# Moving six of sixteen mixing units of a decoder layer into its tail loop

### What does this kernel compute?

```python
def _L0_attn_ref(x, ...):
    ...
    attn = (1.0 - LAMBDA_INIT) * _rms(attn, g2)
    attn = attn.reshape(b, s_len, E)
    attn = _rms(attn, g3) + attn
    h = jax.nn.gelu(jnp.einsum('bse,fe->bsf', attn, W1), approximate=False)
    out = jnp.einsum('bsf,ef->bse', h, W2) + attn
    return out
...
x = x + _L0_attn_ref(_layernorm(x), ...)
x = x + _L0_xattn_ref(_layernorm(x), ctx_512, ...)
x = x + _L0_ffn_ref(_layernorm(x), ...)
# in the ffn, for each of 8 experts e, gate = count * val_sum:
#   inter = h @ wi.T + bi + (h @ lora_A[e].T) @ lora_B[e].T
#   out  += gate[..., None] * (relu(inter) @ wo.T + bo)
```

### What was edited?

Mixing of units 0 to 9 stays ahead of the loop; units 10 to 15 are mixed inside the loop's steps 3 to 9, a step being one turn of the loop. Those six units use one PSUM bank (bank 1, which the router also uses) for all of turn, hidden product and mixing. The loop is entered at step 3 instead of 2, and the cross-attention of units 0 to 2 and the first part of unit 0's experts are written out between mixing units 5 to 9. The last two head units' norms (and their stores) move partly into the loop. The buffers of the mixing inputs go from two to three deep, and the residual with `x` is added in place. The bias row, which was 16 plain float products with a spread operand of 128 x 128, becomes 8 x 3 split products with a broadcast column. The core of the diff:

```diff
+        TURNED, HIDDEN, MIXED, LONE = 6, 7, 2, 1
+        LATE = 10
+        AHEAD = 7
+        FILLED = 3
+        DEEPEST = UNITS - AHEAD + 1
...
+        def turned_bank(u):
+            return bank[LONE if u.index >= LATE else TURNED]
...
             def turn_attn(u):
...
+                if u.index >= LATE:
+                    pe.wait_ge(f_top1, nth(u, 1, -AHEAD - 1))
+                    pe.wait_ge(m_yd, nth(u, 1, 0))
+                turn(turned_bank(u), m_w[:, u.index % 3]).then_inc(m_turned, 1)
...
             def bias_product(u):
-                pe.wait_ge(s_bwide, 1)
+                pe.wait_ge(s_bwide, 2)
                 for f in range(FT):
-                    for part in range(2):
-                        ins = pe.matmul(bank[7][:, 0:D], spread[:, f, :], woT[part][:, f, :].bitcast(F32),
-                                        start=f == 0 and part == 0, stop=f == FT - 1 and part == 1)
+                    ins = product(pe, bank[BIAS][:, 0:D], lambda p: bicr[p][:, f:f + 1].broadcast_to([P, P]),
+                                  lambda p: woT[p][:, f, :], f == 0, f == FT - 1)
...
             def adapters_in(u):
...
+                if isinstance(u.index, int) and LATE <= u.index + AHEAD + 1 < UNITS:
+                    pe.wait_ge(m_yd, nth(u, 1, AHEAD + 2))
...
-            go(15, mixed)
-            pe.wait_ge(m_yd, UNITS)
...
-            over_units(pe, UNITS, [(4, fed(1)), (1, scores), (3, first(1)), (3, first(2)), (0, turn_context), (2, turn_f),
+            over_units(pe, UNITS, [(4, fed(1)), (1, scores), (1 - AHEAD, late(mixed)), (3, but_first(first(1))), (3, but_first(first(2))), (0, turn_context),
...
+                                   (1, crossed), (3, first(3)), (-AHEAD, turn_attn), (4, fed(3)), (0, queries), (2, first(0)),
+                                   (-AHEAD, hidden), (3, adapted(3)), (3, second(2)), (3, fed(0)), (3, second(3)),
+                                   (2, turn_masks)], FILLED, DEEPEST)
...
-            over_units(act, UNITS, [(4, high(1)), (4, relu(3)), (4, high(2)), (2, bias_copied), (2, f_normalise), (3, f_adhigh),
+            over_units(act, UNITS, [(4, high(1)), (4, relu(3)), (4, high(2)), (1 - AHEAD, late(m_gelus)), (2, f_normalise), (3, f_adhigh),
                                     (4, high(3)), (1, c_exps), (2, f_split), (0, c_context), (3, relu(0)), (3, relu(1)), (1, c_psplit),
```

More of the change, by code:

```diff
@@ L87, in landed, with over_units @@
     return u.turn * (16 * dmas) + 16 * dmas + loops * SLOT_FULL * dmas
-def over_units(eng, units, stages, first=0):
+def over_units(eng, units, stages, first, deepest):
     last = max(lag for lag, _ in stages)
-    deepest = 4 if last <= 2 and first <= 4 else 6
-    assert last + 2 <= deepest and units % 2 == 0
+    ahead = min(lag for lag, _ in stages)
+    assert last + 2 <= deepest and units % 2 == 0 and deepest % 2 == 0 and deepest - ahead >= units * (ahead < 0)
     def step(t, pair=None):
@@ L117, in go, with only @@
         emit(Unit(0, n, n))
+def only(n, emit):
+    return lambda u: emit(u) if u.index == n else None
 def over_all(units, stages, steps):
@@ L257, in decoder @@
             p_exp = sb("p_exp", [P, 2, 512], F32, a)
-            p_qk = sb("p_qk", [P, 2, 2 * KD, SW], F32, a)
-            p_v = sb("p_v", [P, 2, KD, SW], F32, a)
-        p_in = [sem(f"p_in{i}") for i in range(2)]
+        p_in = [sem(f"x_in_and_out{i}") for i in range(2)]
         p_stats, p_var, p_ved, p_rstd = sem("p_stats"), sem("p_var"), sem("p_var_eps"), sem("p_rstd")
@@ L288, in decoder @@
             below("mix", MIX, a)
-            m_w = sb("m_w", [P, 2, TT, D], F32, a)
-            m_x = sb("m_x", [P, 2, TT, D], F32, a)
-            m_xa = sb("m_xa", [P, 2, TT, D], F32, a)
-            m_aT = [pair(f"m_aT{i}", [P, KD, T], a) for i in range(2)]
[L293 to L298, removed]
+            brow = sb("brow", [P, D], F32, a)
+            m_y = sb("m_y", [P, 2, TT, D], F32, a)
+            m_g = sb("m_g", [P, 512], F32, a)
+            m_hT1 = pair("m_hT1", [P, KD, T], a)
+            m_w = sb("m_w", [P, 3, TT, D], F32, a)
+            m_x = sb("m_x", [P, 3, TT, D], F32, a)
+            m_aT = [pair(f"m_aT{i}", [P, KD, T], a) for i in range(2)]
+            m_hT = [pair("m_hT0", [P, KD, T], a), m_hT1]
+        m_win = [sem(f"m_win{i}") for i in range(3)]
+        m_xin = [sem(f"m_xin{i}") for i in range(3)]
         h_sqd, h_ssd, h_msd, h_rhd, h_n1d = sem("h_sqd"), sem("h_ssd"), sem("h_msd"), sem("h_rhd"), sem("h_n1d")
@@ L359, in decoder @@
             f_xb = sb("f_xb", [P, 2, TT, D], F32, a)
-            f_hT = pair("f_hT", [P, FT, T], a)
+            last_hT = pair("f_hT3", [P, 2, T], a)
+        with ExitStack() as a:
+            below("hidden", 21720, a)
+            f_hT = [pair(f"f_hT{j}", [P, 2, T], a) for j in range(3)] + [last_hT]
         c_xin = [sem(f"c_xin{i}") for i in range(2)]
@@ L451, in flat, with hidden_bank, mixed_bank, third @@
             return ap.rearrange("p a b -> p (a b)")
+        def turned_bank(u):
+            return bank[LONE if u.index >= LATE else TURNED]
+        def hidden_bank(u):
+            return bank[LONE if u.index >= LATE else HIDDEN]
+        def mixed_bank(u):
+            return bank[LONE if u.index >= LATE else TURNED if u.index < SHARED else MIXED]
+        def third(u):
+            return 16 * (u.index // 3 + 1)
+        def but_first(emit):
+            return lambda u: None if isinstance(u.index, int) and u.index == 0 else emit(u)
+        def late(emit):
+            return lambda u: emit(u) if u.index >= LATE else None
         def but_first_two(emit):
@@ L551, in load_w @@
                     apart(sp)
-                if u.has(2):
-                    sp.wait_ge(m_turned, nth(u, 1, -1))
+                if u.has(3):
+                    sp.wait_ge(m_turned, nth(u, 1, -2))
                     apart(sp)
-                    sp.wait_ge(m_xad, nth(u, 1, -1))
+                    sp.wait_ge(m_xad, nth(u, 1, -2))
                     apart(sp)
@@ L558, in load_w @@
                 apart(sp)
-                sp.dma_start(m_w[:, u.slot], tiles(w_d)[u.index]).then_inc(m_win[u.slot], 16)
+                sp.dma_start(m_w[:, u.index % 3], tiles(w_d)[u.index]).then_inc(m_win[u.index % 3], 16)
             def load_mx(u):
-                if u.has(2):
-                    sp.wait_ge(m_xad, nth(u, 1, -1))
+                if u.has(3):
+                    sp.wait_ge(m_yd, nth(u, 1, -2))
+                else:
+                    sp.wait_ge(p_turned, KD * SU)
                 apart(sp)
-                sp.dma_start(m_x[:, u.slot], x_t[u.index]).then_inc(m_xin[u.slot], 16)
+                sp.dma_start(m_x[:, u.index % 3], x_t[u.index]).then_inc(m_xin[u.index % 3], 16)
             def store_x1(u):
@@ L619, in _ @@
             go(3, store_x1)
-            go(7, load_w, load_mx)
+            go(7, load_w)
             go(4, store_x1)
-            go(8, load_w, load_mx)
+            go(7, load_mx)
+            go(8, load_w)
             go(5, store_x1)
-            go(9, load_w, load_mx)
+            go(8, load_mx)
+            go(9, load_w)
             go(6, store_x1)
-            go(10, load_w, load_mx)
+            go(9, load_mx)
+            go(2, load_x1, load_context)
+            go(10, load_w)
             go(7, store_x1)
[L628 to L631, removed]
+            go(10, load_mx)
             go(8, store_x1)
[L633 to L644, removed]
             def store_out(u):
@@ L837, in hidden @@
                     for k in range(KD):
-                        ins = product(pe, bank[HIDDEN][:, f * T:(f + 1) * T],
+                        ins = product(pe, hidden_bank(u)[:, f * T:(f + 1) * T],
                                       lambda p: w1T[p][:, k, f * P:(f + 1) * P],
@@ L850, in mixed @@
                     pe.wait_ge(h_smd, 2 * ROUNDS * SU)
-                mixed_bank = bank[TURNED if u.index < SHARED else MIXED]
                 for i in range(TT):
                     for k in range(KD):
-                        ins = product(pe, mixed_bank[:, i * D:(i + 1) * D],
+                        ins = product(pe, mixed_bank(u)[:, i * D:(i + 1) * D],
                                       lambda p: m_hT[u.slot][p][:, k, i * P:(i + 1) * P],
@@ L968, in emit @@
                         pe.wait_ge(f_hsd, nth(u, 4, (-3, 0, -1)[j]))
+                    elif j == 0:
+                        pe.wait_ge(m_lo, LATE)
+                    elif j == 1:
+                        pe.wait_ge(s_browd, 1)
+                    else:
+                        pe.wait_ge(m_yd, LATE)
                     for c in range(2):
@@ L1048, in _ @@
             go(7, head_turn(0))
+            go(0, turn_context)
             go(4, mixed)
+            go(0, turn_cx)
             go(7, head_turn(1), head_turn(2), head_turn(3), turn_attn)
+            go(0, queries)
             go(6, hidden)
             go(5, mixed)
-            go(0, turn_context)
+            go(0, scores)
             go(8, turn_attn)
```

(197 more changed lines are left out.)

123 lines of the change are left out of this document (31 added, 92 removed).

### What does the profiler show before the change?

One profiled execution on the slowest core, in us unless ns is written; L12 is line 12 of the kernel. 1 busy time (PEld: TensorE's weight loads), 2 busy tenths in 40 slices (PEclk: granted clock), 3 DMA queues, 4 the chain that ended last, 5 costly groups with the idle time before them and its releaser, 6 DMA issues.

```text
span 730.5 us, 21610 instructions
## 1 busy us (share of the span) xinstructions
PE 648.1 (89%) x8346; PEld 605.7 (83%) x8346; DVE 475.2 (65%) x1144; ACT 370.3 (51%) x838; POOL 363.6 (50%) x401
## 2 busy tenths in 40 slices
PE   4686879889798877777799999999999999999997
PEld 4465768667687777776699999999999999999997
DVE  4844546767465865643778777777777777776762
ACT  4352436657565745532356644555455644554432
POOL 0121235976586799621344554554654554553322
PEclk9787989989997998898799999999999999999999
DMA  9658657446746543521000111001110111000000
GB/s 285 70 62 105 111 74 108 108 75 97 111 110 133 184 159 102 188 100 37 23 22 1 38 38 38 24 13 36 36 36 0 36 36 36 21 15 16 16 16 29
DMA packets 84139, 50.12 MB, mean 69 GB/s; under 512 B 31320, under 2 KB 83808, under 8 KB 84064
## 3 DMA queue, kind: packets, MB, share of 16 engines
q1 hardware_dynamic: 84064, 49.07, 30.3%
HBM read 23.88 MB, written 12.58 MB: 50 GB/s over the span
## 4 chain that ended last, share of the span: by engine, by line
PE 66%; issue 10%; POOL 7%; DVE 6%; DMA 4%; SPq 4%; ACT 2%; POOLq 0%; DVEq 0%; ACTq 0%
PE banks L660 52%; PE banks L779 4%; DMA h_qk<-p_qk 3%; PE banks L713 3%; POOL h_rh L1991 2%; PE banks L797 2%; POOL f_hT_lo L1975 2%; SPq L518 2%; POOL m_xa L1921 1%; PE banks L815 1%; PE banks L868 1%; DMA n_gw<-in_L_ffn_gate_w_dram 1%; SPq L533 1%; PE banks L728 1%; DVE h_wn L1774 1%
## 5 line engine op out<-in xcount | busy, mean ns | idle before, releaser
L1975 POOL TENSOR_TENSOR f_hT_lo<-f_hs,f_hT_hi 128x512 fp32r<-128x512 f32 x64 | 87.3, 1364 | 105.3 <-ACT f_hT_hi L1301 105.3
L1991 POOL TENSOR_TENSOR h_rh<-h_ms,mhalf 128x16 f32<-128x16 f32 x32 | 95.4, 2989 | 0.5
L1726 DVE SCALAR_TENSOR_TENSOR f_hs<-banks,nbic,f_h 128x256 f32<-128x256 f32 x128 | 54.5, 478 | 45.4 <-PE banks L660 45.4
L660 PE MATMUL banks<-woT_hi,f_hT_lo 128*128 128x256 f32 x256 | 74.9, 292 | 0.2 <-POOL f_hT_lo L1975 0.2
L660 PE MATMUL banks<-f_adT_hi,lbT_lo 128*128 128x256 f32 x256 | 73.7, 288 | 0.0
L660 PE MATMUL banks<-f_xT_hi,wiT_hi 128*128 128x256 f32 x256 | 72.9, 285 | 0.0
L660 PE MATMUL banks<-f_xT_hi,wiT_lo 128*128 128x256 f32 x256 | 72.9, 285 | 0.0
L660 PE MATMUL banks<-f_xT_lo,wiT_hi 128*128 128x256 f32 x256 | 72.6, 283 | 0.0
L660 PE MATMUL banks<-woT_hi,f_hT_hi 128*128 128x256 f32 x256 | 72.4, 283 | 0.0
L660 PE MATMUL banks<-woT_lo,f_hT_hi 128*128 128x256 f32 x256 | 72.3, 283 | 0.0
L660 PE MATMUL banks<-f_adT_lo,lbT_hi 128*128 128x256 f32 x256 | 72.3, 282 | 0.0
(11 more groups left out here) (262 smaller groups left out, 2039.5 us busy)
## 6 DMA issues: line engine op xcount, KB each, us to landing
h_qk<-p_qk SPq DMA_DIRECT2D x64, 128.0 KB, 4.8
xin<-in_x_dram SPq DMA_DIRECT2D x16, 256.0 KB, 5.8
h_v<-p_v SPq DMA_DIRECT2D x128, 32.0 KB
attn_scratch<-h_wn SPq DMA_DIRECT2D x16, 256.0 KB, 3.3
m_w<-attn_scratch SPq DMA_DIRECT2D x16, 256.0 KB, 2.8
m_x<-in_x_dram SPq DMA_DIRECT2D x16, 256.0 KB, 3.0
x_scratch<-m_y SPq DMA_DIRECT2D x16, 256.0 KB, 2.9
c_x<-x_scratch SPq DMA_DIRECT2D x16, 256.0 KB, 2.8
```

Of the source, the lines that this page charges most:

```text
L660: ins = pe.matmul(acc, left(a), right(b), start=first and n == 0, stop=last and n == 2, skip_group_check=skip)
L1726: ins = dve.scalar_tensor_tensor(out=f_hs[:, j % 2, c * T:(c + 1) * T], in0=bank[HB[j]][:, c * T:(c + 1) * T], scalar=nbic[:, f:f + 1], in ...
L1975: pool.tensor_tensor(lo, f_hs[:, j % 2], hi.bitcast(F32), ALU.subtract).then_inc(f_hlo, 1)
L1991: pool.tensor_tensor(h_rh[:, H * i:H * i + H], h_ms[:, H * i:H * i + H], mhalf[:, 0:H], ALU.pow).then_inc(h_rhd, 1)
```

### How long did it take before?

| what | value |
|---|---|
| device time, median of 3 runs | 731.98 us (725.89 to 732.44) |
| span of the profiled execution | 730.5 us |
| TensorE matmuls busy | 648.1 us (89%) |
| VectorE busy | 475.2 us (65%) |
| ScalarE busy | 370.3 us (51%) |
| GpSimd busy | 363.6 us (50%) |
| share of TensorE in the chain that ended last | 66% |

### What was predicted before the run?

TensorE bounds the kernel, with gaps and a slow clock before the tail loop. Ceiling about 40 us (25.5 gaps, 10 clock, 4 bias row), less 12 us gaps and 4 us stalls: gain about 24 us, 708 us, range 695 to 725.

### What happened to the run time?

Faster: a run takes 4.7% less time than it did.

The kernel after takes 696.28 us (median of 4 runs, 691.28 to 699.64) beside 731.75 us before: a ratio of 0.953, 95% interval 0.948 to 0.958, or some 35 us less. A disturbed execution, which takes longer, is left out of ratios and intervals but not of medians.

A forecast was written before the change was run, and what follows sets the result against it.

The forecast's parts named there:

- the sum: Three removable terms before the tail loop, gaps 25.5 us, clock about 10 us, bias row 4 us: together about 40 us.
- the named part of the change: Six mixing units move into the saturated loop steps; their products are neither removed nor cheaper in number.
- What it can remove is the gaps and the slow clock: Around the six moved mixing units, the change can remove TensorE's gaps and slow clock, not the products.
- the reason given for the gaps: Before the tail loop, mixing units end and cross-attention starts nearly alone; TensorE is busy 74.47 of 100 us.
- the chains that stay in the opening after the change: Serial chains in the new opening: heads' last norms, three units of cross-attention, first router; about 12 us kept.
- The ceiling, 25.5 us of gaps and 10 us of slow clock: Stretch before the tail loop: 25.5 us idle, and 0.14 of 74.47 busy us, about 10 us, from clock 0.86.
- Bias row 4 us: Bias row: 5.7 + 5.3 us of plain float products become 24 split ones, 6.8 us, so 4 us less.
- 12 us of gaps kept in the opening: New opening before the loop: its serial chains keep about 12 us of gaps and slow clock.
- 4 us of stalls in the loop: Tail loop: one shared bank and up to two table loads in each of six steps cost 4 us of stalls.
- The way to the other side, each step waiting 6 us for the one bank: Seven mixing steps each wait some 6 us for bank, table load and late heads: 42 us, near 735; slower 0.09.
- the terms kept back: Taken off the gain: about 12 us of gaps and slow clock in the opening, 4 us of stalls in the tail.

### Why was the prediction right, and where its terms were off?

It said 708 us, range 695 to 725, faster: the time was 696.28 us, inside the range near its low end. The gain was 35 us where 24 were forecast. That it stayed inside owes something to luck: the main cause was not in the sum, and the range was wide enough for what was missing.

The main cause of the gain is that the last head units' norms, and with them the late mixing units (10 to 15) that hang on them, no longer stand ahead of the loop's opening (the first cross-attention chains, the first router and the bias row). With only these norms put back ahead of the loop, the kernel takes 728.11 us instead of 696.28, and TensorE waits 27.6 us in one piece. In the kernel before with the mixing of units 10 to 15 left out, leaving the norms out as well brings 18 us (710.43 to 692.2). The two stand beside each other, so that the norms alone pay less: with the late mixing kept ahead of the loop, replacing the powers in these norms by multiplies brought only 2 to 8 us. No run leaves these norms out whole while the late mixing is kept there. The last multiply of these norms on VectorE, first before, then after (start us, us):

```profile
301.78 1.33 DVE L1774 TENSOR_TENSOR h_wn<-h_wn,h_t 128x1024 f32<-128x1024 f32 x1 [0.34 <-ACT h_t L1329]
```

```profile
394.64 1.27 DVE L1800 TENSOR_TENSOR h_wn<-h_wn,h_t 128x1024 f32<-128x1024 f32 x1
```

It moved from 301.78 us, with the whole opening behind it, to 394.64 us, in the middle of full steps of TensorE. Units 12 to 15 of the mixing need these norms, so the late mixing had to move with them; in that sense the named part of the change made the gain possible, without being shown to be cheaper itself.

Point by point:

- *"What it can remove is the gaps and the slow clock": right, but the reason given for the gaps was not.* It put them down to mixing units that end and a cross-attention chain that starts nearly alone. The mixing units are no cheaper for the move: leaving units 10 to 15 out saves 18 to 20 us in the kernel before and 21 to 26 us in the kernel after. The norms in front were not seen as what holds the opening, although GpSimd was busy for 38.7 of the 40 us from 260 to 300 us in the kernel before; the prediction named the heads' last norms only among the chains that stay in the opening after the change.
- *The ceiling, 25.5 us of gaps and 10 us of slow clock: too small.* It took busy time for work. In the full loop of the kernel before 855 products pass in 100 us, one every 0.117 us, although each lasts some 283 ns: they overlap. Of the 471 instructions from 260 to 360 us, 32 are the bias row's passes, 8.24 us; the other 439 would take 51.4 us at that pace. So the work was about 60 us, not the 64 us that 74.47 us of busy time at a clock of 0.86 gave, and the room 40 us instead of 35.5. The Trainium skill, "TensorE: Matmul & The Clock Gate", section "Back-to-back issue gap", calls the spacing of products in a stream what matters for sustained throughput; these traces agree, with 0.117 us beside 283 ns for a single one.
- *Bias row 4 us: right for its products*, 4.3 us on the chain, though by the wrong numbers (durations that overlap). The whole edit of the bias row is worth 4 to 8 us: with it alone the kernel took 718.82 us, beside 725.99 us with the same placement of tiles and the old row. Products behind the old row ran at a granted clock of 0.57, behind the new one at 1.00.
- *The pace of the loop: missed altogether.* 64 bytes of placement shorten a full step from 23.51 to 23.17 us, about 5 us in all (3 to 10 us by the times with the tiles moved alone).
- *12 us of gaps kept in the opening: near.* From 260 to 340 us the kernel after passes 563 instructions, which take 65.1 us at the 8.65 in a us of its own full loop; 15 of 80 us are lost.
- *4 us of stalls in the loop: right, 1.5 us in step 3 and 2.5 us behind it.* Table loads did come, two in each step with mixing. TensorE's waits for late mixing in the kernel after from 309 to 340 us, then all its waits from 339 to 476 us:

```profile
PE banks L687 <- DVE m_aT_lo L1502: 0.8, 1, 0.8
PE banks L687 <- DVE m_hT_lo L1584: 0.7, 1, 0.7
```

```profile
PE banks L687 <- DVE m_hT_lo L1584: 2.5, 5, 0.5
```

- *The way to the other side, each step waiting 6 us for the one bank:* it did not happen; 0.5 us a step.

So the terms kept back were near, and the ceiling was sized at 40 us where these counts give about 49 (40 + 4.3 + 5); less the 15 and 2.5 us that is some 32 us, beside the 32.6 us between the two traces. The parts of the 35 us overlap and do not simply add up: norms 18 us (from the side of the kernel before) to 32 us (from the side of the kernel after), the opening laid between mixing units 5 to 9 10.5 us (706.75 us with it put behind unit 9), placement about 5 us, the bias row 4 to 8 us. Norms and late mixing can also be taken as one: left out of the kernel before together, they save 38 us (730.22 to 692.2), and in the loop that mixing costs 21 to 26 us, so moving both pays 12 to 17 us if the norms cost nothing there, which no run shows. With some 10 us of bias row and placement and the 10.5 us of the opening this comes to 33 to 38 us. Open is what norms ahead of the loop would cost in the best order: only two placements were run.

### What carries over to other kernels?

When TensorE has gaps ahead of a full loop, ask for each engine's queue what the first link of the loop's chain stands behind, and move what is not needed yet out of its way; what has to move along may cost as much in the loop as before and the move still pays. Leave a suspect out of both kernels: if the saving is the same, its place alone was not the gain. Read room in a stretch from the number of products at the pace of a full stretch, not from busy time, and before crediting an edit with a small change of a whole loop, run the kernel with nothing but the same shift of its tiles.

### What did the runs show of the hardware?

- The placement of tiles sets the pace of a full TensorE: with all later tiles 64 bytes further on, the same instructions at a granted clock of 1.00 take 23.17 instead of 23.51 us a step. The groups of TensorE from 400 to 500 us, before and with the tiles moved, show it on products of the output weights, and a few ns on others:

```profile
L660 PE MATMUL banks<-woT_hi,f_hT_hi 128*128 128x256 f32 x69 | 19.5, 283 | 0.0
```

```profile
L661 PE MATMUL banks<-woT_hi,f_hT_hi 128*128 128x256 f32 x73 | 20.3, 278 | 0.0
```

  All ten traces divide this way: the four kernels without the 64 bytes take 23.51 us a full step, the six with them, as an unused pair of tiles or as the new bias row's, 23.17 us. Which tile matters, and why, was not tried.
- One engine's queue stops another engine's work with which it shares no data: 27.6 us of TensorE for norms on GpSimd. The Trainium skill, "PSUM — Partial Sum Buffer", section "Engine vs sequencer instructions", says that the queues of ScalarE, VectorE and GpSimd are strict first in, first out; the run with the norms put back agrees.
- A power on GpSimd over 128 x 16 numbers takes 2.9 us, four in a row 11.88 us; a subtraction over 128 x 512 takes 1.36 us there.
- A change of table on ScalarE takes 1283 ns, and Gelu started 0.01 us after it. The chain of the kernel after in one step with mixing:

```profile
359.31 0.52 issue
359.83 1.28 ACT L1223
361.11 0.01 issue
361.12 0.61 ACT m_g L1223
```
